# Two-layer graph attention kernel: the product of attention weights by values as one fp32 product for all graphs, M of layer 1 as split products, and a new order of the instructions

### What is the reference?

```python
def _L0_gnn_ref(X, A, Wv, bv, aw, ab, Wk, bk):          # X (64,128,256), A (64,128,128), K = 3
    Xw = X @ Wv + bv
    sj, si = Xw @ aw[:d, 0], Xw @ aw[d:, 0]
    e = leaky_relu(sj[:, None, :] + si[:, :, None] + ab[0], negative_slope=0.2)
    alpha_matrix = A * jnp.exp(e)
    transition = alpha_matrix / (jnp.sum(alpha_matrix, axis=-1, keepdims=True) + 1e-12)
    H, Xk = 0, X
    for k in range(3):
        H = H + Xk @ Wk[k] + bk[k]
        Xk = transition @ Xk
    return relu(H)

def _L1_gnn_ref(x, adj, Wq_w, Wq_b, Wk_w, Wk_b, Wv_w, Wv_b):
    query, keyt, value = x @ Wq_w.T + Wq_b, x @ Wk_w.T + Wk_b, x @ Wv_w.T + Wv_b
    weight = adj * jnp.exp(query @ keyt.T)              # per graph
    weight = weight / jnp.sum(weight, axis=2, keepdims=True)
    return weight @ value

x = layernorm(x + _L0_gnn_ref(x, adj, ...))
x = layernorm(x + _L1_gnn_ref(x, adj, ...))
```

### Which lines change?

`o` becomes one fp32 product for every graph. `high_wt`, `low_wt` and `low_v` go; the values are copied unsplit to `v_full`, whose column of ones still gives the denominator of graphs 0 to 5. In the other direction, M is now made by split products, for which Wq and Wk are split by `high_qk` (ScalarE) and `low_qk` (VectorE). The lists of all four compute engines are in a new order.

```diff
+            def high_qk(k):
+                if k == 0:
+                    act.wait_ge(ld_wq, 16)
+                    nc.scalar.copy(wq_hi[:], wq1_raw[:]).then_inc(wqk_hi_set, 1)
+                else:
+                    act.wait_ge(ld_wk, 16)
+                    act.wait_ge(bk_set, 1)
+                    nc.scalar.copy(wk_hi[:], wk1_raw[:]).then_inc(wqk_hi_set, 1)
...
+            def low_qk(k):
+                dve.wait_ge(wqk_hi_set, k + 1)
+                raw, hi, lo = ((wq1_raw, wq_hi, wq_lo), (wk1_raw, wk_hi, wk_lo))[k]
+                nc.vector.tensor_tensor(lo[:], raw[:], hi[:].bitcast(F32), ALU.subtract).then_inc(wqk_lo_set[k], 1)
...
             def high_v(g):
-                nc.scalar.copy(v_hi[:, p, i, 0:D], values_of(g, 0, D)).then_inc(v_hi_set, 1)
-            def high_wt(g): ...
+                nc.scalar.copy(v_full[:, p, i, 0:D], values_of(g, 0, D)).then_inc(v_hi_set, 1)
...
-            def low_v(g): ...
-            def low_wt(g): ...
...
             def m_products():
-                pe.wait_ge(ld_wq, 16)
                 pe.wait_ge(ld_wk, 16)
-                pe.wait_ge(bk_set, 1)
+                wait_for(pe, wqk_lo_set, 0)
+                wait_for(pe, wqk_lo_set, 1)
                 for c in range(C):
-                    for o in range(C):
-                        mm(m_setup[:, c], wq1_raw[:, o, c * 128:(c + 1) * 128], wk1_raw[:, o], start=(o == 0),
-                           stop=(o == C - 1), skip_group_check=True)
+                    part = slice(c * 128, (c + 1) * 128)
+                    split_product(m_setup[:, c], [(wq_hi[:, o, part], wq_lo[:, o, part]) for o in range(C)],
+                                  [(wk_hi[:, o], wk_lo[:, o]) for o in range(C)], True, True)
...
             def o(g):
-                if g >= LAST:
-                    ...
-                wait_for(pe, wt_lo_set, g)
-                pe.wait_ge(v_lo_set, g + 1)
-                split_product(vo_of(g)[:, 0:V_COLS], [(wt_hi[:, p, i], wt_lo[:, p, i])],
-                              [(v_hi[:, p, i], v_lo[:, p, i])], True, True).then_inc(o_mm, 1)
+                columns = D if g >= LAST else D + 1
+                pe.wait_ge(w_set[g], 1)
+                pe.wait_ge(v_hi_set, g + 1)
+                pe.wait_ge(e_score_set, g + 1)
+                pe.wait_ge(e_c_set, g + 1)
+                mm(vo_of(g)[:, 0:columns], w_all[:, p, i], v_full[:, p, i, 0:columns], start=True,
+                   stop=True).then_inc(o_mm, 1)
...
 # ScalarE, first part of the list
-            high_first_x(0); high_z(0); high_first_x(1); high_w(2); high_w(1); high_z(1); high_x(1)
-            leaky_(0); e(0); high_z(2); high_z(3); t_rows_(0); high_w(0); high_t(0); leaky_(1); e(1)
+            high_w(2); high_first_x(0); high_first_x(1); high_z(0); high_z(1); leaky_(0); e(0); high_w(1)
+            t_rows_(0); high_qk(0); high_t(0); high_qk(1); high_z(2); high_z(3); high_x(1); high_u(0)
...
 # VectorE, first part of the list
-            score_columns(); score_constants(); s_columns(0); low_z(0); s_columns(1); low_first_x(0)
-            low_w(2); low_w(1); s_columns(2); s_columns(3); low_z(1); alpha_(0); row_sum_eps_(0)
-            row_inv_(0); low_z(2); low_z(3); split_biases(); low_t(0); low_u(0); low_u(1); alpha_(1)
+            score_columns(); low_w(2); score_constants(); s_columns(0); s_columns(1); low_z(0); low_z(1)
+            alpha_(0); row_sum_eps_(0); row_inv_(0); low_w(1); low_first_x(0); s_columns(2); s_columns(3)
+            low_qk(0); low_t(0); low_qk(1); low_z(2); split_biases(); low_u(0); low_u(1); low_z(3)
...
 # TensorE, the whole list
-            warm_up_later(); score_weights(); score_bias(); z_(0); c_product(); z_(1); u_x(0); spread_s(0)
-            z_(2); z_(3); m_products(); t_transposes(0); spread_s(1); u_x(1); u(0); u(1); u_x(2)
-            bias_product(); u_x(3); h_x(0); h(0); t_transposes(1); h_x(1); h(1); u(2); u(3); z_(4); z_(5)
-            h_x(2); h(2); spread_s(2); x1_transposes(0); h_x(3); h(3); z_(6); g_(0); z_(7); t_transposes(2)
-            u_x(4); u_x(5); u(4); u(5); spread_s(3); x1_transposes(1); vs(0); vs(1); h_x(4); h(4); h_x(5)
-            h(5); t_transposes(3); g_(1); u_x(6); u(6); u_x(7); u(7); o(0); o(1); x1_transposes(2); h_x(6)
-            h(6); h_x(7); h(7); g_(2); vs(2); vs(3); vs(4); x1_transposes(3); o(2); vs(5); last_g(0)
-            last_g(1); o(3); o(4); o(5); vs(6); vs(7); den_mm(6); o(6); den_mm(7); o(7)
+            score_weights(); score_bias(); z_(0); z_(1); c_product(); spread_s(0); warm_up_later(); u_x(0)
+            z_(2); z_(3); t_transposes(0); u_x(1); spread_s(1); u(0); u(1); m_products(); bias_product()
+            u_x(2); h_x(0); h(0); h_x(1); h(1); t_transposes(1); z_(4); z_(5); u_x(3); u(2); u(3)
+            spread_s(2); x1_transposes(0); u_x(4); h_x(2); h(2); h_x(3); h(3); g_(0); t_transposes(2); z_(6)
+            z_(7); u(4); u_x(5); u(5); spread_s(3); vs(0); vs(1); h_x(4); h(4); x1_transposes(1)
+            t_transposes(3); h_x(5); h(5); u_x(6); u(6); g_(1); u_x(7); u(7); h_x(6); h(6); x1_transposes(2)
+            o(0); o(1); h_x(7); h(7); g_(2); vs(2); vs(3); vs(4); x1_transposes(3); o(2); o(3); vs(5)
+            last_g(0); last_g(1); o(4); o(5); vs(6); vs(7); o(6); den_mm(6); den_mm(7); o(7)
```

More of the change, by code:

```diff
@@ L73, in two_layer_graph_kernel @@
         v_raw = sb("v_raw", [128, C, V_COLS])
+        wq_hi, wq_lo = (sb(n, [128, C, D], F32R) for n in ("wq_hi", "wq_lo"))
+        wk_hi, wk_lo = (sb(n, [128, C, D + 2], F32R) for n in ("wk_hi", "wk_lo"))
         m_hi, m_lo = (sb(n, [128, C, D], F32R) for n in ("m_hi", "m_lo"))
@@ L100, in two_layer_graph_kernel @@
         zv_hi, zv_lo = (sb(n, [128, PAIRS, PG, V_COLS], F32R) for n in ("zv_hi", "zv_lo"))
-        v_hi, v_lo = zv_hi, zv_lo
         leaky, alpha = (sb(n, [128, PAIRS, PG, N]) for n in ("leaky", "alpha"))
@@ L115, in two_layer_graph_kernel @@
         x1t_hi, x1t_lo = (sb(n, [128, PAIRS, C, PG, N], F32R) for n in ("x1t_hi", "x1t_lo"))
-        last_v = sb("last_v", [128, PG, D])
+        v_full = sb("v_full", [128, PAIRS, PG, D + 1])
         gv_hi, gv_lo = (sb(n, [128, GV_RING, C, PG, VS_COLS], F32R) for n in ("gv_hi", "gv_lo"))
         e_score, w_all = (sb(n, [128, PAIRS, PG, N]) for n in ("e_score", "w_all"))
-        wt_hi, wt_lo = (sb(n, [128, PAIRS, PG, N], F32R) for n in ("wt_hi", "wt_lo"))
         e_c, den, den_inv, o_scale = (sb(n, [128, PAIRS, PG]) for n in ("e_c", "den", "den_inv", "o_scale"))
@@ L226, in two_layer_graph_kernel @@
         c_mm = sem("c_mm")
+        wqk_hi_set, wqk_lo_set = sem("wqk_hi_set"), [sem(f"wqk_lo_set{k}") for k in range(2)]
         e_c_set, last_g_mm, last_g_hi_set = (sem(n) for n in ("e_c_set", "last_g_mm", "last_g_hi_set"))
@@ L348, in w @@
                 nc.gpsimd.tensor_tensor(w_all[:, p, i], adjt_in[:, p, i], e_score[:, p, i], ALU.mult).then_inc(w_set[g], 1)
[L350 to L354, removed]
             def rstd2_(g):
@@ L361, in rstd2_ @@
                                         ALU.pow).then_inc(rstd2_set, 1)
[L364 to L367, removed]
+            low_first_x(1); low_x(1); low_w(0); rstd1_(0); low_x(3); rstd1_(1); rstd1_(2); w(1); x1_bv_(0)
+            x1_bv_(1); low_v_weights(1); x1_bv_(2); x1_bv_(3); x1_bv_(4); x1_bv_(5); rstd1_(3); rstd2_(0)
+            w(3); x1_bv_(6); x1_bv_(7); rstd2_(1); w(4); w(5); rstd2_(2); rstd2_(3); rstd2_(4); rstd2_(5)
+            rstd2_(6); rstd2_(7)
         @block.scalar
         def _(act):
+            def high_qk(k):
[6 more added lines that the diff above has]
+                    nc.scalar.copy(wk_hi[:], wk1_raw[:]).then_inc(wqk_hi_set, 1)
             def high_first_x(g):
@@ L464, in copy_last_v @@
                 act.wait_ge(vs_mm, g + 1)
-                nc.scalar.copy(last_v[:, i], values_of(g, 0, D)).then_inc(v_hi_set, 1)
+                nc.scalar.copy(v_full[:, g // PG, i, 0:D], values_of(g, 0, D)).then_inc(v_hi_set, 1)
             def e_score_(g):
@@ L501, in y_out_ @@
                                      scale=rstd2[:, p, i:i + 1]).then_inc(y_out_set[g], 1)
-            high_first_x(0); high_z(0); high_first_x(1); high_w(2); high_w(1); high_z(1); high_x(1)
-            leaky_(0); e(0); high_z(2); high_z(3); t_rows_(0); high_w(0); high_t(0); leaky_(1); e(1)
[L506 to L514, removed]
+            high_w(2); high_first_x(0); high_first_x(1); high_z(0); high_z(1); leaky_(0); e(0); high_w(1)
+            t_rows_(0); high_qk(0); high_t(0); high_qk(1); high_z(2); high_z(3); high_x(1); high_u(0)
+            high_u(1); high_w(0); leaky_(1); e(1); h_bias(0); h_bias(1); high_x(2); t_rows_(1); high_m()
+            high_t(1); high_z(4); high_x(3); high_u(2); high_u(3); high_v_weights(0); h_bias(2); h_bias(3)
+            high_x1t(0); leaky_(2); e(2); high_z(5); t_rows_(2); high_t(2); high_g(0); high_v_weights(1)
+            high_z(6); high_z(7); high_u(4); high_u(5); leaky_(3); e(3); h_bias(4); e_score_(0); h_bias(5)
```

(35 more changed lines are left out.)

### Where does the old version spend its time?

The page is one execution under the profiler, slowest core; times in us unless marked ns, Lnnn a source line. Parts: engine busy times, 40 slices in busy tenths (PEclk is TensorE's granted clock), DMA queues, the critical chain, the costliest instruction groups (busy, mean ns, idle before and its releaser), DMA issues.

```text
span 65.0 us, 1258 instructions; the slowest of 8 cores (63.8 to 65.0 us)
## 1 busy us (share of the span) xinstructions
PE 56.3 (87%) x375; PEld 50.8 (78%) x375; DVE 46.6 (72%) x195; ACT 38.1 (59%) x108; POOL 24.1 (37%) x44
## 2 busy tenths in 40 slices
PE   4999985999999999999999999999999998964000
PEld 1369873889899999999999998999997997931000
DVE  2011239077285898998976996999998799999950
ACT  5200293928895578899499755870389691472400
POOL 6000040611500022604000866993358578305640
PEclk9999999999999999999999999999999999999755
DMA  0879889999998000000000000000002200002253
GB/s 0 168 106 250 226 245 284 342 311 323 272 313 310 24 10 5 5 0 0 0 0 10 0 0 0 0 0 0 0 0 81 86 5 5 0 0 81 86 186 131
DMA packets 5328, 6.28 MB, mean 97 GB/s; under 512 B 679, under 2 KB 3914, under 8 KB 5322
## 3 DMA queue, kind: packets, MB, share of 16 engines
q1 hardware_dynamic: 5322, 6.20, 32.2%
HBM read 5.15 MB, written 1.05 MB: 95 GB/s over the span
## 4 chain that ended last, share of the span: by engine, by line
PE 44%; DVE 26%; DMA 10%; issue 6%; SPq 5%; POOL 4%; POOLq 1%; DVEq 0%
PE layer L808 25%; DMA xt_in<-in_xt 10%; PE vo_banks L808 4%; DVE stats L750 4%; PE layer L886 3%; PE vo_banks L866 3%; DVE y L648 2%; DVE gv_lo L689 2%; DVE y L743 2%; PE xg_bank L808 2%; DVE zv_lo L705 2%; POOL rstd L360 2%; SPq L239 2%; SPq L258 2%; PE xg_bank L968 1%
## 5 line engine op out<-in xcount | busy, mean ns | idle before, releaser
L808 PE MATMUL layer<-w_hi,xt_hi 128*128 128x256 f32 (+1 forms) x36 | 10.6, 296 | 0.0
L808 PE MATMUL layer<-w_lo,xt_hi 128*128 128x256 f32 (+1 forms) x36 | 10.2, 283 | 0.0
L808 PE MATMUL layer<-w_hi,xt_lo 128*128 128x256 f32 (+1 forms) x36 | 10.2, 283 | 0.0
L808 PEld LDWEIGHTS layer<-w_hi,xt_hi 128*128 128x128 f32 x36 | 6.8, 189 | 0.2
L360 POOL TENSOR_TENSOR rstd<-var_eps,minus_half 128x1 f32<-128x1 f32 x8 | 4.5, 576 | 6.5 <-DVE var_eps L760 6.5
L808 PEld LDWEIGHTS layer<-w_hi,xt_lo 128*128 128x128 f32 x36 | 6.8, 189 | 0.0
L808 PEld LDWEIGHTS layer<-w_lo,xt_hi 128*128 128x128 f32 x36 | 6.8, 189 | 0.0
L341 POOL TENSOR_TENSOR rstd<-var_eps,minus_half 128x2 f32<-128x2 f32 x4 | 2.8, 704 | 10.8 <-DVE var_eps L663 10.8
L336 POOL TENSOR_TENSOR x_in<-x,bv_all 128x256 f32<-128x256 f32 x8 | 5.8, 742 | 0.0
L886 PE MATMUL layer<-w_raw,xt_in 128*128 128x258 f32 x16 | 4.1, 390 | 1.1 <-DMA xt_in<-in_xt 1.1
L450 ACT ACTIVATE gv_hi<-xg_bank,u_col 128x256 fp32r<-128x256 f32 x6 | 2.5, 476 | 4.0 <-PE xg_bank L808 4.0
(11 more groups left out here) (175 smaller groups left out, 189.1 us busy)
## 6 DMA issues: line engine op xcount, KB each, us to landing
x_in<-in_x SPq DMA_DIRECT2D x4, 256.0 KB, 7.6
out<-y SPq DMA_DIRECT2D x8, 128.0 KB, 1.7
wk_raw<-in_Wk SPq DMA_DIRECT2D x3, 256.0 KB, 7.2
xt_in<-in_xt SPq DMA_DIRECT2D x3, 256.0 KB, 7.6
adj_in<-in_adj SPq DMA_DIRECT2D x4, 128.0 KB, 7.1
adjt_in<-in_adjt SPq DMA_DIRECT2D x4, 128.0 KB, 6.9
wv0t_raw<-in_Wv0t SPq DMA_DIRECT2D x1, 256.0 KB, 2.8
w_raw<-in_Wk SPq DMA_DIRECT2D x1, 256.0 KB, 4.3
```

What stands on the lines that cost most here:

```text
L808: last = mm(to, s, m, start=start and n == 0, stop=stop and n == len(terms) - 1, skip_group_check=True)
```

### How fast was the old version?

| | |
|---|---|
| time, median of 3 runs | 66.88 us (66.58 to 67.02) |
| the profiled execution's own time | 67.05 us |
| its span on the slowest core | 65.0 us (63.8 to 65.0 over the 8 cores) |
| busy on that core | TensorE (PE) 56.3 us (87%), its weight loads (PEld) 50.8, VectorE (DVE) 46.6 (72%), ScalarE (ACT) 38.1 (59%), GpSimd (POOL) 24.1 (37%) |
| chain that ended last | PE 44%, DVE 26%, DMA 10%, issue 6%, DMA queue 5%, POOL 4% |

### Did it help?

Faster: a run takes 0.61% less time than it did.

The changed kernel took 66.40 us (median of 20 runs, 66.09 to 67.25), the kernel before 66.77 us in the same comparison (20 runs). The ratio is 0.9939, with a 95% interval of 0.9913 to 0.9965: faster by 0.4 us, between 0.2 and 0.6 us. The forecast was 66.0 us, 0.9 us faster than the 66.88 us known then. In some executions the cores of a die show a lower granted clock and the time is some per cent longer; every ratio in this document, and every mean span of a core, leaves such executions out, so that a plain median can lie above what its ratio says.

The account below looks back on a forecast made before the run. TensorE was taken to bound the kernel from 13 to 50 us, VectorE after that. Minus 1.4 (VectorE), plus 0.4 (start), plus 0.1 (TensorE) gives minus 0.9 us: 66.0 us, range 64.6 to 67.3.

Parts of the forecast that it names:

- 1.4 us for VectorE instructions that go: VectorE, 49.4 to 53.5 us: four removed low parts of values on the chain, 1.6 us, credited as about 1.4 us gained.
- the first two low parts: The two of six removed low parts of values outside 49.4 to 53.5 us: TensorE is full there, so they bring little.
- The chain of waits of the kernel before: Claimed to run along VectorE from about 36 us to the last store, with VectorE the limit after 50 us.
- The two terms for TensorE: Splitting M saves about 0.3 us; six fp32 output products cost about 0.07 us each, 0.4 us in all; sum plus 0.1 us.
- The loss at the start: Before the first u products: the split of Wq and Wk and the late warm-up lose 0.4 us, an estimate.
- Its first cause: Splitting Wq and Wk adds two VectorE instructions of about 0.69 us, one ahead of the first transition matrix's low part.
- Its second cause: On TensorE, M no longer fills the wait and the late warm-up stands before the first u product; within the 0.4 us.

### Why was the prediction right in direction and too large in size?

**The main cause.** The fp32 output product for all graphs, which takes the low parts of values and weights (the remainders that a split product needs) out of the lists, made the kernel faster: put alone into the old kernel, with the old order and M as it was, it took 66.46 us against 66.84 us, a ratio of 0.9946 (0.9909 to 0.9984), and the whole change has 0.9939 (0.9913 to 0.9965). In the time of the slowest core split M adds nothing (the changed kernel with M from fp32 operands has 0.9935, 0.9889 to 0.9980), and neither does the new order, as far as these ratios can tell. The mean span of a core puts only 0.09 us of 0.21 us on the product alone (64.37, 64.28 and 64.16 us), and so a part on the order. The new order with the old output product was not run, so its own share stays open.

The forecast held the direction, but gave 0.56 to a gain of over 1% and 0.26 to what came, a change within 1%. In part the direction is luck: in the old order the stretch that was credited gave nothing, and the gain came from a place that the forecast put aside.

**The step that failed: 1.4 us for VectorE instructions that go.** The prediction took four low parts of values, 1.6 us in VectorE's full stretch between 49.4 and 53.5 us, and credited 1.4 us of it. That stretch lies behind the transposes of the last pair. From these to the end the kernel took 13.30 us before, 13.34 us with the fp32 product alone and 12.89 us in the changed kernel: nothing in the old order, 0.41 us in the new one. The room couldn't be used in the old list. VectorE, like ScalarE and GpSimd, goes through its list in order, and its next call was the denominator (den) of graph 2, which waits for TensorE: that wait grew from 0.33 to 0.70 us when the low parts were gone, and at the dens of graphs 3 and 5 new waits of 0.14 to 0.19 us for TensorE appeared. From the start of the score and value products of graph 6 to the den of graph 7, where the list holds no removed call, the kernel with the fp32 product alone took 4.39 us, before 4.13 us. The Trainium skill says in "Perfetto Trace Analysis" (Tensor Engine Instruction) that these three engines are strict first-in, first-out queues; the trace agrees, with those 0.70 us for which VectorE stood still while later calls were in its list.

**Where the gain came from instead.** The prediction said that the first two low parts lie where TensorE is full and bring little. The chain of waits of the kernel before, which it followed along VectorE from about 36 us on, runs through just these two:

```profile
38.49 0.74 DVE zv_lo L705 x2
```

They were ahead of the low part of the last transition matrix, for which TensorE waited: three starts around the u product of graph 6 take 0.24 us without them and 0.50 us with them. The page showed no idle time there, as the modelled end of one product overlaps the wait for the next. The wait for the low part of the weights of graph 2 went as well: the distance from the last transpose to the output product of graph 2 fell from about 0.32 us to 0.11 us. So with the fp32 product alone TensorE reached the products of graph 6 0.43 us sooner behind the first z product of pair 1, and VectorE's tail gave 0.26 us of it back. The 0.17 us that remain are less than the measured 0.4 us, though inside its interval of 0.1 to 0.6 us; the rest isn't found in the stages.

**What the order did.** It turned room into progress at one place and lost time at others. The second layer norm of graph 3 moved ahead of the last g, so that from the last low part of g to its last instruction VectorE was busy 7.65 us in the changed kernel and 8.33 us before (slowest cores), and the stretch from the products of graph 6 to the den of graph 7 fell from 4.13 to 3.61 us. With that layer norm and the output product of graph 3 ahead of it, the start of graph 6's products comes 0.12 us later, counted from the transposes of the last pair; the trace doesn't part the two. The first z product of pair 1 starts at 10.94 us in place of 10.71 us (medians of the cores). Two VectorE instructions put back into the new order, 0.96 us at the place of the low parts of graphs 4 and 5, move the start of graph 6's products by 0.80 us: in the new order such room is worth most of its time, which in the old order it wasn't. Two moves in the old lists (the scores and the weights of graph 7 earlier), with the fp32 product, took 66.18 us, a ratio of 0.9925 (0.9894 to 0.9956): by the ratios as good as the whole new order.

**The two terms for TensorE were right.** The prediction had M 0.3 us cheaper and each fp32 output product 0.07 us dearer. M takes 1.44 us in place of 1.75 us, and an output product 0.43 us with the delay of its successor in place of 0.37 us.

**The loss at the start, forecast as 0.4 us.** Its first cause was right: the low part of the first transition matrix stands behind the low part of Wq, which costs 0.2 us (3.35 us in place of 3.15 us from the first z product of pair 1 to the first u product, with and without split M). Its second cause, the late warm-up ahead of the first u product, could not be shown: with it back at the head of the list the kernel took 66.35 us, as the changed kernel did, and the first z product of pair 1 came no earlier (11.36 us in place of 10.94 us). What the prediction left out is the new order at the head of ScalarE's list: its table load of 1.28 us ran at 0.74 us before and at 5.3 to 6.7 us in the changed kernel, behind VectorE's copy into the weights that the load's call rounds, and the score columns of the first spread stand behind it. TensorE waited for them on one core of the changed kernel (0.58 us) and on four with the warm-up at the head (0.47 to 0.86 us); no run put that call back, so its price stays open.

### What carries over to other kernels?

Before an instruction's time is credited, look at the call behind it in the same list: if that call waits for another engine, its removal only lengthens that wait, until the list is reordered so that something ready stands there. A "fully busy" TensorE should be read by the distance of its starts, since a wait of 0.25 us hides under modelled ends. When a list gets a new first call, ask what that call waits for, since all that stood free at the start now waits behind it. And when the start of a core hangs on a transfer, compare stages behind that start and not ends, since the start alone spread over 1.3 us in one execution.

### What did the runs show of the hardware that was not expected?

The instruction put back has the size of the low parts that were removed, but reads both operands from SBUF, where the low parts read one from PSUM. Its durations, in ns, are minimum, median and maximum. First one core of the kernel with four put back, then one of the kernel with two:

```profile
L708 DVE TENSOR_TENSOR zv_lo<-v_full x4: 414/792/966, 43.8 to 51.1; 128x256 fp32r<-128x256 f32 x4
```

```profile
L708 DVE TENSOR_TENSOR zv_lo<-v_full x2: 416/479/542, 51.0 to 52.0; 128x256 fp32r<-128x256 f32 x2
```

All four ran while GpSimd did its 128x256 additions, and took up to 0.97 us; the fastest took 0.41 us. The removed ones took 0.405 to 0.425 us. GpSimd lost too: four of its additions in a row took 3.20 us there and 2.83 us in the changed kernel. The two give the comparison: on all eight cores the first ran with no GpSimd instruction beside it and took 0.41 to 0.42 us, and the second began beside a 128x128 multiplication on GpSimd and took 0.54 to 0.55 us. The Trainium skill, in "SBUF — State Buffer" (Who interferes with whom), says that a VectorE instruction with two SBUF inputs contends with a GpSimd instruction that reads SBUF. These durations agree, but for the first of the four, which ran beside an addition and took its usual 0.41 us; which of two overlapping instructions pays isn't shown here.
